# The routing stage's threshold search written out, and a paired last transform in the scan stage

### Which function is being tuned?

```python
# each expert keeps its cap highest-weighted tokens
top_vals, top_idx = jax.lax.top_k(logits, TOPK)          # TOPK = 2 of E = 8
w = jax.nn.softmax(top_vals, axis=-1)
cap = max(int(math.ceil(N / E * CF)), 1)
key_mat = jnp.where(flat_idx[None, :] == jnp.arange(E)[:, None], w_flat[None, :], NEG)
kv, ki = jax.lax.top_k(key_mat, cap)
...
# Fourier branch of the state-space layer, x of 256 channels x 256 positions
xf = jnp.fft.fftn(x, axes=(-2, -1))
xc = jnp.concatenate([xf.real, xf.imag], axis=1)
xc = lax.conv_general_dilated(xc, fft_conv_w, (1,), [(2, 2)], ...)
xc = jax.nn.silu(xc + fft_conv_b[None, :, None])
re, im = jnp.split(xc, 2, axis=1)
x_out = jnp.fft.ifftn(lax.complex(re, im), axes=(-2, -1))
z_out = jnp.max(jax.nn.silu(z), axis=-1, keepdims=True)
v = jnp.abs(x_out * z_out)
```

### What was edited?

The 15 steps of the search are written out instead of looped. The table `bits`, which was shifted right by two after each step, now has an entry for each step, which GpSimd fills with memsets. In the scan stage, VectorE forms sums and differences of Z at mirrored positions into ZF (`fold`, at unit 8); the first pass of the inverse transform reads ZF, and each matmul of the second pass writes 256 columns instead of 512, one half of PSUM for each parity, with a small extra table `odd`. The steps of the Fourier branch are spread over the units in another way, with none in unit 8.

```diff
@@ -153,7 +153,7 @@
 
 class MambaConstants:
 
-    LOADS = 7
+    LOADS = 8
     FOLD_LOADS = 3
 
     def __init__(self, nc, ctx):
@@ -165,6 +165,7 @@
         self.xp = sb("xp", [P, 2, 2, 96])
         self.dtT = sb("dtT", [DR, 2, DI])
         self.wout = sb("wout", [P, 2, DM])
+        self.odd = sb("odd", [P, 2, L])
         self.small = sb("small", [P, 96])
         self.ident = sb("ident", [P, P])
         self.loaded, self.fold_loaded = sem("loaded"), sem("fold_loaded")
@@ -174,7 +175,7 @@
             sp.dma_start(dst[:], t[name]).then_inc(self.fold_loaded, 16)
         sp.dma_start(self.wk[:], t["cwT"].unsqueeze(0).broadcast_to([P, 2, 4, DI])).then_inc(self.loaded, 16)
         for dst, name in ((self.winT, "winT"), (self.small, "small"), (self.xp, "xpT"), (self.dtT, "dtT"), (self.wout, "woutT"),
-                          (self.ident, "ident")):
+                          (self.ident, "ident"), (self.odd, "odd")):
             sp.dma_start(dst[:], t[name]).then_inc(self.loaded, 16)
 
 
@@ -201,12 +202,12 @@
     ROW = 2 * L
     UNITS, NB = 16, 4
 
-    FFT_STEPS = [2, 2, 6, 7, 7, 6, 7, 7, 4, 4, 4, 4, 4, 4, 4, 4]
+    FFT_STEPS = [4, 3, 7, 7, 7, 6, 6, 4, 0, 4, 4, 4, 4, 6, 6, 4]
     PRE = (0, 2, 4, 6, 8, 10, 12, 14)
     with ExitStack() as ctx:
         sb, ps, sem = makers(nc, ctx, "m")
         winT_s, dft_s, wf_s, wk, xp_s, dtT_s, wout_s = consts.winT, consts.dft, consts.wf, consts.wk, consts.xp, consts.dtT, consts.wout
-        small_s, ident = consts.small, consts.ident
+        small_s, ident, odd_s = consts.small, consts.ident, consts.odd
         negA = sb("negA", [P, 2, 32])
         one = sb("one", [P, 1])
         skip = sb("skip", [P, 2, 2, P])
@@ -217,7 +218,7 @@
         chosen, index = sb("chosen", [P, 2, DM]), sb("index", [P, 2, 1], I32)
         G = sb("G", [P, 2, 2, 4 + L])
         U = sb("U", [P, 2, 2, 512])
-        Z = sb("Z", [P, 4, 2, L])
+        Z, ZF = sb("Z", [P, 4, 2, L]), sb("ZF", [P, 4, 2, L])
         V, V2 = sb("V", [P, 4, L]), sb("V2", [P, 4, L])
         stat = sb("stat", [P, 8, 4])
         u = sb("u", [P, 2, 2, ROW])
@@ -242,7 +243,8 @@
         bc_stored, rows_begun = sem("bc_stored"), sem("rows_begun")
         brow_loaded, crow_loaded = [sem("brow_loaded0"), sem("brow_loaded1")], [sem("crow_loaded0"), sem("crow_loaded1")]
         job_ready, job_evicted = sem("job_ready"), sem("job_evicted")
-        fft_ready, fft_evicted, conv_out, z_taken = sem("fft_ready"), sem("fft_evicted"), sem("conv_out"), sem("z_taken")
+        fft_ready, fft_evicted, z_taken = sem("fft_ready"), sem("fft_evicted"), sem("z_taken")
+        folded = sem("folded")
         index_ready, gathered, moe_step, moe_stored = sem("index_ready"), sem("gathered"), sem("moe_step"), sem("moe_stored")
         softplus_parts, dx_ready = sem("softplus_parts"), sem("dx_ready")
         exp_ready, dbu_done, scan_done = sem("exp_ready"), sem("dbu_done"), sem("scan_done")
@@ -279,7 +281,7 @@
                 e = int(np.searchsorted(limits, n))
                 ends[j] = e + 1 - (limits[e] - n) / FFT_STEPS[e]
         assert max(ends.values()) <= UNITS
-        PARTS1, PARTS0, MAXZ = 5, 14, 9
+        PARTS1, PARTS0, MAXZ, FOLD = 5, 14, 9, 8
         END_ACT, END_DVE = (2.05, 3.05), (1, 2, 3)
 
         with nc.Block() as block:
@@ -508,8 +510,7 @@
                             wait(z_taken, i)
                         ins = act.activation(Z[:, k, :, :], psF[:].rearrange("p (s k) -> p s k", s=2), ACT.Identity, bias=fcb(k))
                         if k == 3:
-                            ins.then_inc(conv_out, 1)
-                            act.wait_ge(conv_out, i + 1)
+                            link(ins)
                             ins = act.activation(Z[:], Z[:], ACT.Silu)
                     elif j < S4:
                         k = j - S3
@@ -610,7 +611,12 @@
                                 wait(fft_evicted, i * FJOBS + j)
                                 if j == S1:
                                     pe.wait_ge(xntok_loaded, i * 16 + 16)
-                            mm = pe.matmul(psF[:], lhsT=lhsT, rhs=rhs, start=n == 0, stop=n == len(mms) - 1)
+                                if j == S3:
+                                    pe.wait_ge(folded, i + 1)
+                            if j < S4:
+                                mm = pe.matmul(psF[:], lhsT=lhsT, rhs=rhs, start=n == 0, stop=n == len(mms) - 1)
+                            else:
+                                mm = pe.matmul(psF[:, n // 2 * 256:n // 2 * 256 + 256], lhsT=lhsT, rhs=rhs, start=n % 2 == 0, stop=n % 2 == 1)
                         mm.then_inc(fft_ready, 1)
 
                     for s in range(2):
@@ -620,11 +626,12 @@
                                                   for a in range(2) for t in range(5)])
                     for k in range(4):
                         s, kc = k // 2, k % 2
-                        yield from stage(S3 + k, [(Z[:, m, s, kc * P:(kc + 1) * P], dft_s[:, m // 2, m % 2, :]) for m in range(4)])
+                        yield from stage(S3 + k, [(ZF[:, m, s, kc * P:(kc + 1) * P], dft_s[:, m // 2, m % 2, :]) for m in range(4)])
                     for k in range(4):
                         s, dc = k // 2, k % 2
-                        yield from stage(S4 + k, [(U[:, kc, s, a * 256 + dc * P:a * 256 + (dc + 1) * P], dft_s[:, a, kc, :])
-                                                  for a in range(2) for kc in range(2)])
+                        part = lambda kc, a: U[:, kc, s, a * 256 + dc * P:a * 256 + (dc + 1) * P]
+                        even = dft_s[:, 0, 0, 0:256]
+                        yield from stage(S4 + k, [(part(0, 0), even), (part(1, 1), odd_s[:, 1, :]), (part(0, 1), even), (part(1, 0), odd_s[:, 0, :])])
 
                 def total(i, un):
 
@@ -742,10 +749,22 @@
                         y0 = y[:].rearrange("p c (s l) -> p s c l", s=2)
                         dve.tensor_tensor(y0, y0, V[:].rearrange("p (s c) l -> p s c l", s=2), ALU.add).then_inc(y_ready, 1)
 
+                def fold(i):
+
+                    dve.wait_ge(fft_evicted, i * FJOBS + S3)
+                    low, high = Z[:, :, :, 1:128], Z[:, :, :, 129:256][:, :, :, ::-1]
+                    dve.tensor_tensor(ZF[:, :, :, 1:128], low, high, ALU.add)
+                    dve.tensor_tensor(ZF[:, :, :, 129:256], low, high, ALU.subtract)
+                    dve.tensor_copy(ZF[:, :, :, 0:1], Z[:, :, :, 0:1])
+                    dve.tensor_copy(ZF[:, 0:2, :, 128:129], Z[:, 2:4, :, 128:129])
+                    dve.tensor_scalar(ZF[:, 2:4, :, 128:129], Z[:, 0:2, :, 128:129], -1.0, None, ALU.mult).then_inc(folded, 1)
+
                 def turn(i, has_last, has_next):
                     for s in range(UNITS):
                         scan(i, s, 0)
                         scan(i, s, 1)
+                        if s == FOLD:
+                            fold(i)
                         if has_last:
                             finish(i - 1, s)
                         if s == PARTS1:
@@ -817,7 +836,8 @@
         pos = sb("pos", [P, 2, NT], I32)
         m, w = sb("m", [P, 3, NT]), sb("w", [P, 3, NT])
         kept, dest = sb("kept", [P, 2, NT]), sb("dest", [P, 2, NT])
-        bits = sb("bits", [P, 2, 3, NE], I32)
+        STEPS = 15
+        bits = sb("bits", [P, STEPS, 2, 3, NE], I32)
         thr, cand, acc = sb("thr", [P, NE], I32), sb("cand", [P, 3, NE], I32), sb("acc", [P, 3, NE], I32)
         t3, cnt3 = sb("t3", [P, 3, NT, NE]), sb("cnt3", [P, 3, NE])
         cnt, need, first = sb("cnt", [P, NE]), sb("need", [P, NE]), sb("first", [P, NE])
@@ -918,9 +938,10 @@
                     pool.sem_clear(semaphore)
                 pool.memset(zeros[:], 0.0).then_inc(const_ready, 1)
                 pool.memset(ones[:], 1.0).then_inc(const_ready, 1)
-                for k, (added, step) in enumerate(((1, 1), (2, 3), (3, 1))):
-                    pool.memset(bits[:, 0, k, :], added << 28)
-                    ins = pool.memset(bits[:, 1, k, :], step << 28)
+                for i in range(STEPS):
+                    for k, (added, step) in enumerate(((1, 1), (2, 3), (3, 1))):
+                        pool.memset(bits[:, i, 0, k, :], added << 28 - 2 * i)
+                        ins = pool.memset(bits[:, i, 1, k, :], step << 28 - 2 * i)
                 ins.then_inc(const_ready, 1)
                 pool.wait_ge(slots_zeroed, 16)
                 with pool.Fori(0, NT // (2 * G)) as i:
@@ -971,20 +992,17 @@
 
                 dve.wait_ge(const_ready, 3)
                 dve.sem_clear(step_done)
-                with dve.Fori(0, 15) as i:
-                    done[0] = 0
-                    link(dve.tensor_tensor(cand[:], thr[:].unsqueeze(1).broadcast_to([P, 3, NE]), bits[:, 0], ALU.bitwise_or))
+                done[0] = 0
+                for i in range(STEPS):
+                    link(dve.tensor_tensor(cand[:], thr[:].unsqueeze(1).broadcast_to([P, 3, NE]), bits[:, i, 0], ALU.bitwise_or))
```

(7 more changed lines are left out.)

### What does the profiler show before the change?

One profiled execution on the slowest core, in us unless ns is written; L12 is line 12 of the kernel. 1 busy time (PEld: TensorE's weight loads), 2 busy tenths in 40 slices (PEclk: granted clock), 3 DMA queues, 4 the chain that ended last, 5 costly groups with the idle time before them and its releaser, 6 DMA issues. The chain is left out here.

```text
span 2609.3 us, 27093 instructions
## 1 busy us (share of the span) xinstructions
PE 2066.4 (79%) x8841; PEld 1229.2 (47%) x8841; DVE 1894.4 (73%) x1882; ACT 1157.1 (44%) x1989; POOL 1069.0 (41%) x680
## 2 busy tenths in 40 slices
PE   3602959989899898998989988114899899898996
PEld 2301814334343343433434333013777777787785
DVE  5720047997979979799797988377767877876865
ACT  2001454665555565555655554143334444443432
POOL 0054026666657566575665766101022122122120
PEclk7855979999999999999989999656999999999998
DMA  7001333233233333332332322440000000000000
GB/s 274 1 22 53 110 108 136 103 108 145 108 114 119 105 131 106 114 134 90 132 133 98 123 91 105 105 132 20 5 21 1 20 19 1 20 9 11 16 7 11
DMA packets 110229, 206.17 MB, mean 79 GB/s; under 512 B 10488, under 2 KB 87475, under 8 KB 93152
## 3 DMA queue, kind: packets, MB, share of 16 engines
q1 hardware_dynamic: 104288, 195.90, 21.3%
q0 software_dynamic: 5888, 9.61, 1.9%
HBM read 181.72 MB, written 27.26 MB: 80 GB/s over the span
## 5 line engine op out<-in xcount | busy, mean ns | idle before, releaser
L400 POOL TENSOR_TENSOR m_h<-m_h,m_crow 128x1024 f32<-128x1024 f32 x256 | 596.1, 2350 | 426.3 <-DVE m_h L707 248.7
L714 DVE TENSOR_TENSOR_SCAN m_h<-m_dA,m_h 128x1024 f32<-128x1024 f32 x256 | 571.9, 2276 | 162.5 <-ACT m_dA L498 159.2
L644 PE MATMUL m_psY<-m_h,mc_ident 128*128 128x512 f32 x768 | 364.6, 612 | 34.3 <-DVE m_h L720 29.9
L498 ACT ACTIVATE m_dA<-m_delta,m_negA 128x510 f32<-128x510 f32 x512 | 325.2, 678 | 109.6 <-DVE m_h L714 108.8
L707 DVE TENSOR_TENSOR m_h<-m_brow,m_dx 128x2048 f32<-128x2048 f32 x128 | 336.8, 2631 | 3.7 <-PE m_psY L644 3.3
L613 PE MATMUL m_psF<-m_G,mc_wf 128*128 128x512 f32 x640 | 300.6, 617 | 16.2 <-ACT m_Z L509 16.2
L644 PEld LDWEIGHTS m_psY<-m_h,mc_ident 128*128 128x128 f32 x768 | 147.8, 194 | 226.7 <-issue 181.2
L1522 PE MATMUL a_bank<-a_XT,a_M 128*128 128x128 f32 (+1 forms) x1536 | 198.2, 272 | 35.2 <-DVE a_XT L1859 34.5
L613 PEld LDWEIGHTS m_psF<-m_G,mc_wf 128*128 128x128 f32 x640 | 122.3, 196 | 192.3 <-issue 162.9
L1522 PEld LDWEIGHTS a_bank<-a_XT,a_M 128*128 128x128 f32 (+1 forms) x1536 | 172.5, 182 | 54.8 <-DVE a_XT L1859 50.7
L1522 PE MATMUL a_bank<-a_QT,a_X 128*128 128x128 f32 (+1 forms) x1536 | 175.6, 267 | 0.0
(11 more groups left out here) (317 smaller groups left out, 3343.1 us busy)
## 6 DMA issues: line engine op xcount, KB each, us to landing
m_brow<-bc_scratch SPq DMA_DIRECT2D x64, 1024.0 KB, 5.0
m_crow<-bc_scratch SPq DMA_DIRECT2D x64, 1024.0 KB, 4.7
cr_convw<-in_convw SPq DMA_DIRECT2D x1, 5120.0 KB, 23.1
e_w<-in_w SPq DMA_DIRECT2D x16, 256.0 KB, 2.9
slots_scratch<-r_zeros SPq DMA_DIRECT2D x1, 2560.0 KB, 9.3
e_xs<-slots_scratch SPq DMA_DIRECT2D x8, 320.0 KB, 5.0
rows_scratch<-e_ys POOLq DMA_DIRECT2D x8, 320.0 KB, 4.8
xrows<-in_x SPq DMA_DIRECT2D x4, 512.0 KB, 5.3
```

Source lines behind the costliest of these rows:

```text
L400: pool.tensor_tensor(hs, hs, crow[:, g % 2, 2 * k:2 * k + 2, :], ALU.mult).then_inc(hc_done, 1)
L498: ins = act.activation(dA[:, e % 2, n, :, 1:], dr, ACT.Exp, scale=negA[:, r, k:k + 1])
L644: mm = pe.matmul(psY[:, c, :], lhsT=ident[:], rhs=turned(h[:, un % NB, n, :]), start=False, stop=un >= 14 and n == last - 1)
L714: dve.tensor_tensor_scan(hq, dA[:, k].rearrange("p n s l -> p (n s l)"), hq, 0.0, ALU.mult, ALU.add).then_inc(scan_done, 1)
```

### How fast was the old version?

| | before |
|---|---|
| time, median of 3 (lowest to highest) | 2617.36 us (2616.86 to 2619.84) |
| profiled execution: time, span | 2611.02 us, 2609.3 us |
| busy: PE, DVE | 2066.4 us (79%), 1894.4 us (73%) |
| busy: ACT, POOL | 1157.1 us (44%), 1069.0 us (41%) |
| 1200 to 1360 us (160 us of the scan stage): PE, DVE, ACT, POOL busy | 146.05, 139.86, 92.60, 104.38 us |
| granted clock in that stretch | 0.97 |
| search in routing: first candidate; one late step | at 51.65 us; 109.48 to 114.63 us, 5.15 us |

### Did it help?

The edit saved 0.93% of the run time.

| | before | after |
|---|---|---|
| time, median of 4 (lowest to highest) | 2617.70 us (2616.86 to 2619.84) | 2594.47 us (2590.16 to 2595.26) |
| ratio, 95% interval | | 0.9907 [0.989, 0.9924] |
| profiled execution: time, span | 2611.02, 2609.3 us | 2595.26, 2593.6 us |
| busy: PE, DVE | 2066.4, 1894.4 us | 2024.8, 1922.6 us |
| search, from the first candidate to the operation behind it | 78.04 us (51.65 to 129.69) | 65.23 us (52.78 to 118.01) |

The kernel became 23.2 us (0.9%) faster. The forecast said 36.6 us. The six turns of the last row run from one product for y to the seventh. The two profiled executions are only 15.7 us apart, less than the medians.

The account below looks back on a forecast made before the run. It took both changed stages to lie on the path that sets the end: 2617.4 - 12.6 (search) - 24 (scan stage) = 2581 us, with 2558 to 2605 us holding it 8 times in 10.

Parts of the forecast that it names:

- the scan stage, where 24 us were forecast: Scan stage: shorter waits from freed TensorE time, less some of the folding, net 3 us a turn, 24 us in eight.
- The search, forecast at 12.6 us: Routing's threshold search: the shift (0.19 us) and the loop's turn (0.68 us idle) go; 0.84 x 15 = 12.6 us.
- the 84 further memsets end in time: Routing: GpSimd's memsets, at most 0.10 us each from 35.1 us, are done by 43.5 us, before the search at 51.65 us.
- TensorE's fold work of 3.68 us still fits into a step: Routing: TensorE's work between two counts still just fits when a search step shrinks from 5.15 to 4.3 us.
- Half of the freed TensorE time comes back as shorter waits, 3.5 us a turn: Scan stage, last transform: 256 columns instead of 512 free 7.3 us of TensorE a turn; half shortens VectorE's waits.
- The new table uses the freed time to lighten the middle: Scan stage: TensorE time is freed late in the turn, but the new table uses it to lighten the crowded middle.
- The folding costs 3 us a turn, placed where VectorE waited 8.20 us: Scan stage, VectorE: two operations of about 1.22 us and three tiny ones, placed in its wait where the convolution ends.
- The way to the slower side: Scan stage: 3 us of folding and 2 us of waiting add to each turn, giving 2645 us; slower: 0.05.

### Why the prediction had the direction right and the size and cause of the larger term wrong

A turn is one of the eight passes of the scan stage, each over two sequences and in 16 units. In each unit VectorE runs two scans that need decays from ScalarE, and the table of steps says how much Fourier work TensorE does. Six turns are what the traces are compared over.

The main cause of the measured 23.2 us is twofold. The written-out search gives 11.4 us by itself (2616.6 to 2605.2 us). The scan stage's part gives 9.7 us, and that is a difference of two large terms: the new table of steps alone makes the kernel 47.2 us faster (2569.4 us), and the paired transform, for whose sake the stage was changed, takes 37.5 us back (2606.9 us for table, folding and halved transform together, with the search looped). The forecast was 2581 us with 2558 to 2605 us around it, and 2594.5 us lies inside. For the scan stage, where 24 us were forecast and 9.7 us came, that is luck: a gain that the prediction gave to the wrong part outweighed costs that it had left out.

- **The search, forecast at 12.6 us.** Right, with the mechanism. In the trace a step shrank from 5.15 to 4.28 us and the search from 78.04 to 65.23 us; the kernel with this alone gained 11.4 us. The claim that the 84 further memsets end in time held. That TensorE's fold work of 3.68 us still fits into a step held in the kernel after, with 0.17 to 0.35 us to spare, but not always: with the written-out search alone it took 6.01 us once, at a granted clock of 0.61, and that step 6.18 us, so that the search shrank by 10.7 us only.
- **Half of the freed TensorE time comes back as shorter waits, 3.5 us a turn.** This is the step that failed. TensorE's busy time fell by 6.7 us a turn (881.39 to 841.30 us in six), but none of that is gained. With the new table and 256 columns, but no folding (its output is not the reference's), the kernel took 2592.4 us, 22.9 us more than with the new table and 512 columns. The freed time lies in units 13 to 15, where VectorE sets the pace. TensorE has finished and waits 6.6 us for VectorE, which adds the two halves of the states before TensorE sums them; the granted clock then falls to 0.50, 1.2 GHz instead of 2.4 GHz (in the kernel after from 1303 us, still within the gap, to 1309.2 us; 1.00 at the same place with the table alone). The sum of four instructions takes 3.78 us instead of 1.98 us, and the sum behind it, for which the product for y waits, comes late: that wait is 2.9 us a turn (20.1 us in seven) against 0.8 us (5.9 us in seven) with the table alone. With 256 columns and no folding, in the one turn compared closely, the four instructions take 1.67 us more than with the table alone and the wait is 1.59 us longer.
- The runs show this cost only under the new table. With folding, 256 columns and the old table TensorE idled 6.00 us in the same place, the four instructions took 3.78 us as well, and the product for y waited only 1.8 us in six turns. The old table has one group of four matmuls of the next turn's transform ahead of the last sum; the new one has two, and the second waits some 1 us for ScalarE. So the slow sum costs time where the table leaves no slack behind it. No run filled the gap with other work, apart from the wider matmuls.
- A sentence of the Trainium skill bears on the clock: "TensorE: Matmul & The Clock Gate", section "What's actually happening", has the array at 1.2 GHz when it has been idle and at 2.4 GHz when busy. The trace agrees: weight loads of the same shape take 0.34 us each behind the idle 6.60 us (up to 1309.05 us) and 0.19 us from 1309.62 us on.
- **The new table uses the freed time to lighten the middle.** The table does lighten the middle, but it needs no freed time for it. With 512 columns, the table alone cut the scans' wait from 162.5 to 75.3 us over the stage, and a turn from 160.4 to 154.1 us. TensorE had room at the ends of a turn: in the kernel before it waited 3.24 us there, and behind it the granted clock was 0.57 for 4 us. The new table takes eight steps from units 6 to 8. Four go into units 13 and 14, where 0.80 us of the gap remain, and four into units 0 to 2, so that the convolution's last matmuls end 72.9 us after the product for y instead of 78.5 us, and ScalarE comes sooner to the decays. The granted clock over six turns is 0.99 (0.95 before). Which of these makes how much of the gain wasn't isolated; the clock can have had little to do with the product for y, which waited only 1.5 us in six turns of the kernel before. The prediction gave this gain to the transform, because the two came in one change and it looked only at where VectorE waited, not at where TensorE did. The table also has a price of its own, which the prediction left out: in six turns 12.0 us of wait before the reciprocal, and an addition on VectorE whose group took 28.9 us instead of 14.4 us.
- **The folding costs 3 us a turn, placed where VectorE waited 8.20 us.** Its work was sized right (2.9 us, 17.6 us in six turns), but it isn't hidden. With the new table and the folding, and the last transform at 512 columns (output again not the reference's), the kernel took 2596.3 us. The table takes most of the 8.20 us away: 2.78 us remain in that place with the table alone. And VectorE, working in order, waits 2.76 us at the folding until the SiLU is through, before it may form the next drive of the states. From scan to scan the unit takes 12.11 us with it and 9.81 us without, 2.3 us a turn; the whole cost is 3.1 us a turn (157.2 against 154.1 us), 26.9 us between the medians. With folding, 256 columns and the old table, where the convolution ends later, the wait at the folding is 52.7 us in six turns instead of 21.7 us, and the kernel took 2623.3 us, 6.7 us slower than before.
- **The way to the slower side.** It named 40 us for VectorE held until the SiLU and TensorE idle before the transform, 5 us a turn. VectorE is held, but that makes 3.1 us a turn, 26.9 us; TensorE hardly idles before that transform (0.3 us over the stage in the kernel after). The paired transform costs 37.5 us in all, near the 40 us, but part of it is the late sum for y, which was not named. The table's 6.3 us a turn, which the prediction had not priced by itself, outweighed it.
- The two costs are 26.9 and 22.9 us singly and 37.5 us together by the medians, where the single ones were measured on another chip than the others. In six turns of the traces they are 18.7 and 15.2 us singly and 30.4 us together, so in the steady turns they nearly add up. The rest of the difference wasn't isolated. Table and written-out search without the pairing were not run together.

### What carries over to other kernels?

When a change both shortens the work of an engine and moves it about, price the two apart: here the moving was worth 47 us, and under the new table the shortening cost 23 us by itself. Work taken from an engine counts only in the stretch where others wait for it. Elsewhere it leaves a gap, and here a gap of 6.6 us on TensorE halved the clock for the 3.7 us behind it; whether that costs time depends on what stands between the gap and the next result that someone waits for (2.9 us a turn of waiting with two groups of matmuls there, 0.3 us with one). An operation put on the engine that sets the pace is hidden only if that engine would wait there after the rest of the change too, and if what the operation itself waits for comes no later than the gap begins.

### What did the runs show of the hardware?

- Under the new table a shorter transform on TensorE made the kernel slower: busy time in six turns went from 861.33 to 836.42 us and the stretch from 924.36 to 939.56 us, with the granted clock down from 0.99 to 0.95.
- A turn of the search's loop with its semaphore clear cost VectorE 0.68 us of idle time each time; written out, the next operation starts 0.03 to 0.04 us after the one before.
- An addition of two SBUF operands on VectorE (128x1024, 1.20 us at 1207.18 us) took 3.63 us at 1289.75 us in the kernel after. GpSimd's two products beside it (4.67 us from 1287.63 us) were through at 1292.30 us, and the addition ended 1.1 us after that, at 1293.38 us. This fits the Trainium skill, "SBUF — State Buffer", section "SBUF: two separate sides", which calls the port pair that VectorE and GpSimd share an exclusive lock; no run here took GpSimd's work away to show it. In the kernel before, GpSimd's products were over at 1303.77 us when the same addition started at 1304.52 us, and it took 1.20 us. The mean of the twelve additions in six turns is 1200 ns before, 2412 ns with the new table alone and 2312 ns in the kernel after, where it makes 13.3 us.
- The logits' matmuls at the start, the same in all kernels, took 12.1 us in the profile before and 13.8 us in that after; so 1.7 us of the difference of the two profiled executions are neither part's doing. From the search's end to the first product for y it is 401.0 us before and 407.8 us after, but also 407.5 and 407.7 us in kernels whose search is still looped. So this stretch hides another 6.8 us of the gain in these two executions, and why its length changes is open.
